# Attention: seven PSUM banks divided as four and three instead of three and two pairs

## The chip, the core and the metric

The kernel runs on one core of a Trainium2 chip. The metric is the device time of one execution in microseconds. Engines are named as the profile names them: PE is TensorE (matmul; PEld its weight loads), DVE is VectorE, ACT is ScalarE, POOL is GpSimd, SP is SyncE, which here issues most transfers. PSUM is the memory that PE writes: eight banks, each of 512 fp32 numbers per partition. DVE and ACT read it.

## The reference

The block is a chain of four layers with residuals on x of shape (2, 2048, 256): a neural memory, a product-key memory of experts, multi-head attention with low-rank projections, and the product-key memory again. The change touches only the attention:

```
Q = (x @ W_dq) @ W_uq ; K = (x @ W_dkv) @ W_uk ; V = (x @ W_dkv) @ W_uv     16 heads of width 16
scores = Q K^T / sqrt(16), causal (query sees keys at or before it), per batch and head
attn = softmax(scores) ; out = (attn @ V) @ W_o
```

So there are 2 x 16 = 32 heads over 2048 queries and keys, in fp32 accuracy.

## The kernel before, in words

The stages follow each other on the chip: memory, experts, projections, attention (`attention_units`), experts. Attention works in eight units of four heads. A unit has 4 query blocks of 512; for each block the key tiles of 128 up to the diagonal are gone through, one step (n, qb, kt) each: 4 + 8 + 12 + 16 = 40 steps per unit, 320 in all. The first 4 qb steps of a block are wide (512 queries); its last four lie on the diagonal and are narrow: 512, 384, 256 and 128 queries are left, and a mask is added by two small matmuls per head.

Two things are done in each step, for different query blocks.

*The scores and the values.* `scores(g, pair)` (line 2037) computes the transposed scores of step g for two heads, one matmul per head (line 2045), into a tile `p_s[pair]` of two PSUM banks; the four score matmuls of a step are called S0 to S3 here. Each has 50 rows: 48 of the split query and key, and two that bring in minus the maximum of the query's row. ACT then takes the exponential of both heads of a pair in one instruction (line 2106, `prob`). `weigh_values(g)` (line 2058) multiplies the exponentials with the values and with a column of ones, in fp32, for four heads into one bank `p_o`; this is called PV here. PE does PV of a step one step later.

*The maxima of later query blocks.* The row maximum must be known before the scores' two extra rows exist. `row_scores` (line 1991) computes a piece of untransposed scores (line 1998) into the next bank of a ring, `p_ring`, of `RING` = 3 banks; DVE takes the maximum of each piece (line 2125). A unit has 160 such pieces. Other work goes through the same ring: the maxima are turned and split (`turn_maxima`, `split_maxima`), and the output of a finished block is turned (`turn_output`) and divided by the sum on DVE (`normalise`). Everything that uses a ring bank is called a turn. `attention_plan` (line 1825) lays out by weights which turns stand in which step, some half a unit ahead of the scores that need them. In a middle unit the 40 steps hold, block by block, 5 7 2 1 | 5 5 5 4 4 3 3 2 | 4 6 4 4 4 7 6 6 6 5 3 2 | 4 6 5 4 5 6 5 5 4 4 5 5 4 3 3 1 turns, a few of them ("r") without a bank. Most pieces are 512 wide. From step 298 on, in the last unit, no maxima are left.

Each engine runs its instructions in order. PE's order in a step is (line 2075): S0, S1; the first third of the turns; S2, S3; the second third; PV of the step before; the last third. The waits that set the order around the change are these. PE's `scores(g, pair)` waits until the exponential of the same pair in the step before is done (line 2041), so that the pair's banks are free:

```python
above(pe, s["prob_ready"], 2 * g + pair - 1)
```

PE's `row_scores` waits until DVE has taken the piece that held the bank, `RING` turns ago (line 1994, `turn_taken`). ACT waits for the pair's scores (line 2103) and until PV of two steps ago has read the `prob` buffer. PV waits for both exponentials of its step (line 2058). After a block's last PV, ACT copies `p_o` out (line 2095). SP stores outputs and loads the units ahead; its waits hang on `pv_done`, `m_ready` and `ao_ready`, not on the semaphores that the change counts otherwise.

PSUM before: `p_s` 2 x 2 banks, `p_o` 1, `p_ring` 3: eight.

Of the kernel before, what the change touches and what calls it, by code (L numbers as in the profile page):

```python
# [9 lines left out]
P = 128  # L10
# [4 lines left out]
BLK = 512  # L15
# [5 lines left out]
ONE = 1  # L21
# [1501 lines left out]
HG = 4  # L1523
# [7 lines left out]
KS_ROWS = len(PAIRS) * DK  # L1531
M_ROWS = 2
M_SCALE = 1024.0
HALVES, HP = 2, HG // 2
HALF = P // HALVES
# [1 line left out]
NEG = -1e30  # L1537
UNIT = sum(STEP * qb + STEP for qb in range(QB))
LOAD_AT, LOAD_EVERY = 2, 2
RING = 3  # L1540
LEAD, CATCH_UP = 0.58, 1.6


# [333 lines left out]
def attention_units(nc, sem, unit, later, out_t, qk_dram, v_dram, ao_dram, ident):  # L1877
# [3 lines left out]
    with ExitStack() as ctx:  # L1881
        def sb(name, shape, dt=F32):
            return ctx.enter_context(nc.sbuf_tensor("at_" + name, shape, dt))

        def pb(name, shape):
            return ctx.enter_context(nc.psum_tensor("at_" + name, shape, F32))

        identb, mask_rows, mask_cols = unit.identb, unit.mask_rows, unit.mask_cols
        q = [unit.q0] + [sb(f"q{i}", [P, HP, SEQ], F16) for i in range(1, SLOTS)]
        k = [unit.k0] + [sb(f"k{i}", [P, HP, SEQ], F16) for i in range(1, SLOTS)]  # L1890
        v = [sb(f"v{i}", [P, QT, HG, VC]) for i in range(SLOTS)]
        prob = [sb(f"prob{i}", [P, HG, BLK]) for i in range(2)]
# [2 lines left out]
        recip = sb("recip", [P, STEP, HG])  # L1895
        ao = [sb(f"ao{i}", [P, STEP, GD]) for i in range(2)]
        gate = sb("gate", [P, 1])
        p_s = [pb(f"p_s{i}", [P, 2, BLK]) for i in range(2)]
        p_o = pb("p_o", [P, BLK])
        p_ring = [pb(f"p_ring{i}", [P, BLK]) for i in range(RING)]  # L1900
        names = ("turn_ready", "turn_taken", "row_max_ready", "m_steps", "m_ready",
                 "m_loaded", "s_ready", "prob_ready", "pv_done", "out_copied", "ao_steps", "ao_ready", "ones_set", "floor_set", "p_o_zero",
                 "row_zero")
        s = {n: sem("at_" + n) for n in names}
# [8 lines left out]
        def above(eng, what, value):  # L1913
            if value > 0:
                eng.wait_ge(what, ONE + value)
# [71 lines left out]
        @block.tensor  # L1987
        def _(pe):
            number = 0

            def row_scores(n, h, qt, kb):
                nonlocal number
                slot, bank = n % SLOTS, p_ring[number % RING]
                above(pe, s["turn_taken"], number - (RING - 1))
                cols = piece_columns(qt, kb)
                diagonal = kb == qt // STEP
                hp, at = h // HALVES, h % HALVES * HALF
                last = nc.tensor.matmul(bank[:, 0:cols], q[slot][at:at + KS_ROWS, hp, qt * P:(qt + 1) * P],  # L1998
                                        k[slot][at:at + KS_ROWS, hp, kb * BLK:kb * BLK + cols], start=True, stop=not diagonal)
                for i in range(2 if diagonal else 0):  # L2000
                    last = nc.tensor.matmul(bank[:, cols - P:cols], identb[i][at:at + HALF, :], mask_rows[i][at:at + HALF, :],
                                            start=False, stop=i == 1)
                last.then_inc(s["turn_ready"], 1)
                number += 1

            def turn_maxima(b):
                nonlocal number
                above(pe, s["turn_taken"], number - (RING - 1))
                pe.wait_ge(s["row_max_ready"], ONE + b + 1)
                nc.tensor.transpose(p_ring[number % RING][:, 0:P], row_max[:], ident[:]).then_inc(s["turn_ready"], 1)  # L2010
                number += 1

            def turn_output(b):
                nonlocal number
                bank = p_ring[number % RING]
                above(pe, s["turn_taken"], number - (RING - 1))
                pe.wait_ge(s["out_copied"], ONE + b + 1)
                for t in range(STEP):
                    last = nc.tensor.transpose(bank[:, t * P:(t + 1) * P], out_t[:, t * P:(t + 1) * P], ident[:])
                last.then_inc(s["turn_ready"], 1)  # L2020
                number += 1

            def take_turns(of_step):
                for turn in of_step:
                    if turn[0] == "o":
                        turn_output(turn[1])
                    elif turn[0] == "m":
                        turn_maxima(turn[1])
                    elif turn[0] == "max":
                        kind, n, h, qt, kb = turn  # L2030
                        if n and (h, qt, kb) == (0, 0, 0):
                            unit_loaded(pe, n)
                        if n == 0 and qt % STEP == 0 and (h, kb) == (0, 0):
                            pe.wait_ge(first_loaded[qt // STEP], ONE + 16 * (N_LOADS - 1))
                        row_scores(n, h, qt, kb)

            def scores(g, pair):
                n, qb, kt = steps[g]
                slot, off = n % SLOTS, P * max(0, kt - STEP * qb)

                above(pe, s["prob_ready"], 2 * g + pair - 1)
                diagonal = kt >= STEP * qb
                for j in range(HALVES):
                    at, end = j * HALF, j * HALF + KS_ROWS + M_ROWS
                    last = nc.tensor.matmul(p_s[pair][:, j, off:BLK], k[slot][at:end, pair, kt * P:(kt + 1) * P],  # L2045
                                            q[slot][at:end, pair, qb * BLK + off:(qb + 1) * BLK],
                                            start=True, stop=not diagonal)
                for i in range(2 if diagonal else 0):
                    for j in range(HALVES):
                        at = j * HALF  # L2050
                        last = nc.tensor.matmul(p_s[pair][:, j, off:off + P], identb[i][at:at + HALF, :], mask_cols[i][at:at + HALF, :],
                                                start=False, stop=i == 1)
                last.then_inc(s["s_ready"], 1)

            def weigh_values(g):
                n, qb, kt = steps[g]
                off = P * max(0, kt - STEP * qb)
                pe.wait_ge(s["prob_ready"], ONE + 2 * g + 2)
                if g == 0:
                    pe.wait_ge(v_loaded, ONE + 16)  # L2060
                if kt == 0:

                    above(pe, s["out_copied"], n * QB + qb)
                for h in range(HG):
                    last = nc.tensor.matmul(p_o[32 * h:32 * h + VC, off:BLK], v[n % SLOTS][:, kt, h, :], prob[g % 2][:, h, off:BLK],  # L2065
                                            start=kt == 0, stop=kt == STEP * qb + STEP - 1)
                last.then_inc(s["pv_done"], 1)

            pe.wait_ge(s["made"], ONE + 3)
            pe.wait_ge(unit.turned, ONE + 16 * 3 * HALVES)  # L2070
            take_turns(prologue)
            pe.wait_ge(unit.first_ones, ONE + 1)
            pe.wait_ge(s["ones_set"], ONE + SLOTS - 1)
            pe.wait_ge(s["p_o_zero"], ONE + 1)
            for g in range(NST):
                if steps[g][2] == 0:
                    pe.wait_ge(s["m_loaded"], ONE + (starts.index(g) + 1) * 16 * M_ROWS * HG)
                a, b = (len(turns[g]) + 1) // 3, (2 * len(turns[g]) + 1) // 3
                scores(g, 0)
                take_turns(turns[g][:a])  # L2080
                scores(g, 1)
                take_turns(turns[g][a:b])
                if g:
                    weigh_values(g - 1)
                take_turns(turns[g][b:])
            weigh_values(NST - 1)
            turn_output(len(ends) - 1)

        @block.scalar
        def _(act):  # L2090
            def copy_out(b):

                act.wait_ge(s["pv_done"], ONE + ends[b] + 1)
                above(act, s["ao_ready"], b)
                nc.scalar.copy(out_t[:], p_o[:]).then_inc(s["out_copied"], 1)

            for c in range(unit.BLOCKS, QB):
                unit.load_keys(act, c)
            for g in range(NST):
                n, qb, kt = steps[g]  # L2100
                off = P * max(0, kt - STEP * qb)
                for pair in range(2):
                    act.wait_ge(s["s_ready"], ONE + 2 * g + pair + 1)

                    above(act, s["pv_done"], g - 1)
                    nc.scalar.activation(prob[g % 2][:, 2 * pair:2 * pair + 2, off:BLK], p_s[pair][:, :, off:BLK],  # L2106
                                         ACT.Exp).then_inc(s["prob_ready"], 1)
                if g - 1 in ends:
                    copy_out(ends.index(g - 1))
            copy_out(len(ends) - 1)  # L2110
# [328 lines left out]
```

## Time and profile before

| | us |
|---|---|
| median of 3 runs (lowest, highest) | 3195.38 (3191.94, 3197.16) |
| the profiled execution's own time | 3194.25 |
| span of the profiled execution | 3192.5 |
| busy in the span: PE | 2999.3 (94%) |
| DVE | 2665.9 (84%) |
| ACT | 1635.7 (51%) |
| POOL | 707.9 (22%) |
| granted clock of TensorE, mean | 0.976 of full speed |
| row maxima, line 2125, 1280 instructions, DVE busy | 697.7 |
| exponentials, line 2106, 640 instructions, ACT busy | 544.8 |

Busy time is the time in which at least one instruction of the engine runs. Matmuls overlap each other in the records and their ends are modelled, so a busy PE is not a PE at its peak. The span starts with the first profiled instruction; the profiled execution's own time is 1.75 us longer than its span. The attention stage lies between 1325 and 2188 us of the span; the first unit's scores start at 1349, the other units follow at intervals of about 102.5 us from 1486.6 on, and the last unit ends at 2185.

### The profile page before, as it was taken

Reading aid. Unit: us, or ns where it says so; the run is one execution under the profiler, and the core shown is the slowest. Engines: PE = TensorE matmul, PEld = TensorE weight load, DVE = VectorE, ACT = ScalarE, POOL = GpSimd, SP = SyncE. Lnnn points to the kernel's source line nnn. Section 1 sums busy time; section 2 is a strip of 40 time slices with the busy share of each in tenths; the row PEclk is TensorE's granted clock in tenths of the full one; section 3 lists DMA queues with packets and bytes.
Section 4 is the critical chain, followed back from the end, with each engine's and each line's share of the span. In section 5 each row is a group of like instructions: output and inputs, shape, how many; then the busy total and the mean of one; then the engine's idle time right before and its main releaser. Section 6 shows DMA issues by size and latency. Waiting matters only on the chain. (4 is left out here: it accounts for less than half of the span.)

```text
span 3192.5 us, 93676 instructions
## 1 busy us (share of the span) xinstructions
PE 2999.3 (94%) x38914; PEld 2127.8 (67%) x38914; DVE 2665.9 (84%) x8916; ACT 1635.7 (51%) x2256; POOL 707.9 (22%) x353
## 2 busy tenths in 40 slices
PE   7997799999999998899999999998689999999998
PEld 6886578888888887523333333334478888888887
DVE  5658899898898996788899989984798989989895
ACT  4534545454544443346666666675454544444442
POOL 0000234333333332000000000000143433333333
PEclk9999999999999999789999999999899999999999
DMA  4216000000000002521011101005200000000000
GB/s 155 88 39 198 11 12 23 16 19 12 22 12 16 16 16 92 165 44 27 22 35 26 28 25 27 8 7 162 67 12 16 19 12 22 12 22 12 19 9 18
DMA packets 122078, 124.95 MB, mean 39 GB/s; under 512 B 29430, under 2 KB 109750, under 8 KB 121654
## 3 DMA queue, kind: packets, MB, share of 16 engines
q1 hardware_dynamic: 113174, 111.03, 11.5%
q10 hardware_dynamic: 8480, 7.93, 0.8%
q8 instruction: 307, 5.03, 0.7%
q14 instruction: 117, 0.96, 0.1%
HBM read 72.16 MB, written 46.40 MB: 37 GB/s over the span
## 5 line engine op out<-in xcount | busy, mean ns | idle before, releaser
L414 POOL TENSOR_TENSOR f_hidden<-f_weighted,f_hidden 128x1024 f16<-128x1024 f32 x256 | 612.1, 2391 | 1042.4 <-DVE f_x_w L781 961.0
L520 PE MATMUL f_p_hid<-f_xtc,kin_in 128*128 128x256 f16 x6144 | 757.0, 274 | 7.1 <-ACT f_hidden L625 7.1
L2125 DVE TENSOR_REDUCE at_part_max<-at_p_ring 128x1 f32<-128x512 f32 (+3 forms) x1280 | 697.7, 604 | 76.4 <-PE at_p_ring L1998 45.3
L531 PE MATMUL f_p_out<-kout_in,f_hidden 128*128 128x256 f16 x6144 | 750.6, 273 | 9.1 <-POOL f_hidden L414 9.1
L2106 ACT ACTIVATE at_prob<-at_p_s 128x1024 f32<-128x1024 f32 (+3 forms) x640 | 544.8, 896 | 292.9 <-PE at_p_s L2045 151.8
L531 PEld LDWEIGHTS f_p_out<-kout_in,f_hidden 128*128 128x128 f16 x6144 | 584.4, 98 | 126.9 <-POOL f_hidden L414 10.4
L625 ACT ACTIVATE f_hidden<-f_p_hid 128x512 f32<-128x512 f32 x512 | 304.4, 597 | 704.9 <-PE f_p_hid L520 703.3
L520 PEld LDWEIGHTS f_p_hid<-f_xtc,kin_in 128*128 128x128 f16 x6144 | 600.2, 98 | 86.5 <-ACT f_hidden L625 9.7
L1998 PE MATMUL at_p_ring<-at_k,at_q 48*128 48x512 f16 (+3 forms) x1280 | 399.2, 364 | 55.7 <-DVE at_part_max L2125 31.9
L630 ACT CAST f_hidden<-f_weighted 128x1024 f16<-128x1024 f32 x256 | 345.0, 1348 | 197.7 <-DVE f_weighted L791 197.4
L1998 PEld LDWEIGHTS at_p_ring<-at_k,at_q 48*128 48x128 f16 x1280 | 107.4, 94 | 418.2 <-DVE at_part_max L2125 357.0
L791 DVE TENSOR_TENSOR f_weighted<-f_hidden,f_p_route 128x1024 f32<-128x1024 f32 x256 | 312.4, 1220 | 47.9 <-PE f_p_route L507 44.8
L776 DVE TENSOR_TENSOR f_y_hot<-f_y_iota,f_yq 128x2048 f16<-128x2048 f16 x256 | 342.4, 1338 | 0.0
L2065 PE MATMUL at_p_o<-at_prob,at_v 128*17 128x512 f32 (+3 forms) x2560 | 301.6, 543 | 0.0
L2045 PE MATMUL at_p_s<-at_q,at_k 50*128 50x512 f16 (+3 forms) x1280 | 289.1, 353 | 4.1 <-ACT at_prob L2106 3.2
L507 PEld LDWEIGHTS f_p_route<-f_x_w,f_y_hot 64*128 64x128 f16 x16384 | 222.9, 93 | 83.6 <-issue 75.7
L507 PE MATMUL f_p_route<-f_x_w,f_y_hot 64*128 64x32 f16 x16384 | 247.6, 174 | 28.9 <-DVE f_weighted L791 21.1
L390 POOL IOTA f_rank_iota<- 128x64 uint16 x2 | 0.4, 208 | 1235.7 <-POOLq L2214 926.7
L485 PE MATMUL f_p_sim<-wct_in,row_slots 128*128 128x512 f16 x768 | 209.9, 389 | 22.5 <-POOL row_slots L406 17.4
L718 DVE FIND_INDEX8 f_top_key<-f_top,f_sim 128x8 uint16<-128x64 f32 x1024 | 200.7, 230 | 0.0
L781 DVE TENSOR_TENSOR f_x_w<-f_hot,f_shares 128x1024 f16<-128x1024 f16 x256 | 176.3, 689 | 0.0
L691 DVE MAX8 f_top<-f_sim 128x8 f32<-128x64 f32 x1024 | 138.5, 214 | 10.3 <-issue 7.9
(269 smaller groups left out, 3367.2 us busy)
## 6 DMA issues: line engine op xcount, KB each, us to landing
x<-f_ln_y SPq DMA_DIRECT2D x32, 256.0 KB, 2.8
xt<-f_ln_xt SPq DMA_DIRECT2D x32, 256.0 KB, 3.6
f_xt_in<-xt SPq DMA_DIRECT2D x32, 256.0 KB, 2.7
f_xres<-x SPq DMA_DIRECT2D x32, 256.0 KB, 3.0
at_q<-qk SPq DMA_DIRECT2D x42, 128.0 KB, 2.8
at_k<-qk SPq DMA_DIRECT2D x42, 128.0 KB, 3.0
row_slots<-in_L_attn_a_x SPq DMA_DIRECT2D x18, 256.0 KB, 3.1
v<-ap_v SPq DMA_DIRECT2D x8, 544.0 KB, 3.4
```

Of the source, the lines that this page charges most:

```text
L414: nc.gpsimd.tensor_tensor(lo, weighted[s % WR], hi, ALU.subtract).then_inc(lo_ready, 1)
L507: last = nc.tensor.matmul(p_route[:, u, t, :], y_hot[at:at + HK, s % HR, t // PAIR, :, t % PAIR], x_w[at:at + HK, s % HR, half, t // PAIR, ...
L520: last = nc.tensor.matmul(p_hid[g % 2][:, xp % 2, :], kin_t[:, a, dh, xp * P:(xp + 1) * P], xt[slot][:, b, dh, :], start=i % 6 == 0, stop= ...
L531: last = nc.tensor.matmul(p_out[:, u, :], parts[slot][:, xp, u * P:(u + 1) * P, a], kout[:, b, xp, :], start=g == 0 and i == 0, stop=xp == ...
L625: nc.scalar.activation(hidden[slot][:, 2 * g:2 * g + 2, :], p_hid[g % 2][:], ACT.Gelu, scale=1.0 / E_SCALE).then_inc(gelu_ready, 1)
L630: nc.scalar.copy(hi, weighted[s % WR]).then_inc(hi_ready, 1)
L776: nc.vector.tensor_tensor(y_hot[:, s % HR, :, :, :], y_iota[:].unsqueeze(1).to_broadcast(tall), tokens(yq[slot], tall), ALU.is_equal)
L791: nc.vector.tensor_tensor(weighted[s % WR], h, p_route[:].rearrange("p u t x -> p x u t"), ALU.mult).then_inc(routed, 1)
L1998: last = nc.tensor.matmul(bank[:, 0:cols], q[slot][at:at + KS_ROWS, hp, qt * P:(qt + 1) * P], k[slot][at:at + KS_ROWS, hp, kb * BLK:kb * B ...
L2065: last = nc.tensor.matmul(p_o[32 * h:32 * h + VC, off:BLK], v[n % SLOTS][:, kt, h, :], prob[g % 2][:, h, off:BLK], start=kt == 0, stop=kt ...
L2106: nc.scalar.activation(prob[g % 2][:, 2 * pair:2 * pair + 2, off:BLK], p_s[pair][:, :, off:BLK], ACT.Exp).then_inc(s["prob_ready"], 1)
L2125: nc.vector.reduce_max(part_max[qb][:, row, kb:kb + 1], one[:, 0:cols], axis=AX.X).then_inc(s["turn_taken"], 1)
```

## The change

The seven banks are divided otherwise: `RING` becomes 4, and the scores get a ring of their own of `S_RING` = 3 banks, one head per bank, in place of two tiles of two banks. The heads of all steps are numbered through (`order` = 4 g + head), and head `order` uses bank `order % 3`. Each score matmul has its own wait: head `order` may start when the exponential of head `order - 3` is done. Each head's scores have their own signal, and ACT takes one exponential per head (up to 128x512) in place of one per pair (up to 128x1024): 1280 in place of 640. In the narrow steps the mask matmuls of a pair stand behind both score matmuls of the pair, as before. PV waits for four exponentials in place of two. The number of matmuls, their shapes and the plan of turns stay.

```diff
--- before.py
+++ after.py
@@ -1537,7 +1537,7 @@
 NEG = -1e30
 UNIT = sum(STEP * qb + STEP for qb in range(QB))
 LOAD_AT, LOAD_EVERY = 2, 2
-RING = 3
+RING, S_RING = 4, 3
 LEAD, CATCH_UP = 0.58, 1.6
 
 
@@ -1895,7 +1895,7 @@
         recip = sb("recip", [P, STEP, HG])
         ao = [sb(f"ao{i}", [P, STEP, GD]) for i in range(2)]
         gate = sb("gate", [P, 1])
-        p_s = [pb(f"p_s{i}", [P, 2, BLK]) for i in range(2)]
+        p_s = [pb(f"p_s{i}", [P, BLK]) for i in range(S_RING)]
         p_o = pb("p_o", [P, BLK])
         p_ring = [pb(f"p_ring{i}", [P, BLK]) for i in range(RING)]
         names = ("turn_ready", "turn_taken", "row_max_ready", "m_steps", "m_ready",
@@ -2038,24 +2038,28 @@
                 n, qb, kt = steps[g]
                 slot, off = n % SLOTS, P * max(0, kt - STEP * qb)
 
-                above(pe, s["prob_ready"], 2 * g + pair - 1)
                 diagonal = kt >= STEP * qb
                 for j in range(HALVES):
-                    at, end = j * HALF, j * HALF + KS_ROWS + M_ROWS
-                    last = nc.tensor.matmul(p_s[pair][:, j, off:BLK], k[slot][at:end, pair, kt * P:(kt + 1) * P],
+                    order = HG * g + HALVES * pair + j
+                    above(pe, s["prob_ready"], order - (S_RING - 1))
+                    at, end, bank = j * HALF, j * HALF + KS_ROWS + M_ROWS, p_s[order % S_RING]
+                    last = nc.tensor.matmul(bank[:, off:BLK], k[slot][at:end, pair, kt * P:(kt + 1) * P],
                                             q[slot][at:end, pair, qb * BLK + off:(qb + 1) * BLK],
                                             start=True, stop=not diagonal)
+                    if not diagonal:
+                        last.then_inc(s["s_ready"], 1)
                 for i in range(2 if diagonal else 0):
                     for j in range(HALVES):
-                        at = j * HALF
-                        last = nc.tensor.matmul(p_s[pair][:, j, off:off + P], identb[i][at:at + HALF, :], mask_cols[i][at:at + HALF, :],
+                        at, bank = j * HALF, p_s[(HG * g + HALVES * pair + j) % S_RING]
+                        last = nc.tensor.matmul(bank[:, off:off + P], identb[i][at:at + HALF, :], mask_cols[i][at:at + HALF, :],
                                                 start=False, stop=i == 1)
-                last.then_inc(s["s_ready"], 1)
+                        if i == 1:
+                            last.then_inc(s["s_ready"], 1)
 
             def weigh_values(g):
                 n, qb, kt = steps[g]
                 off = P * max(0, kt - STEP * qb)
-                pe.wait_ge(s["prob_ready"], ONE + 2 * g + 2)
+                pe.wait_ge(s["prob_ready"], ONE + HG * (g + 1))
                 if g == 0:
                     pe.wait_ge(v_loaded, ONE + 16)
                 if kt == 0:
@@ -2099,11 +2103,11 @@
             for g in range(NST):
                 n, qb, kt = steps[g]
                 off = P * max(0, kt - STEP * qb)
-                for pair in range(2):
-                    act.wait_ge(s["s_ready"], ONE + 2 * g + pair + 1)
-
-                    above(act, s["pv_done"], g - 1)
-                    nc.scalar.activation(prob[g % 2][:, 2 * pair:2 * pair + 2, off:BLK], p_s[pair][:, :, off:BLK],
+                for h in range(HG):
+                    act.wait_ge(s["s_ready"], ONE + HG * g + h + 1)
+                    if h == 0:
+                        above(act, s["pv_done"], g - 1)
+                    nc.scalar.activation(prob[g % 2][:, h, off:BLK], p_s[(HG * g + h) % S_RING][:, off:BLK],
                                          ACT.Exp).then_inc(s["prob_ready"], 1)
                 if g - 1 in ends:
                     copy_out(ends.index(g - 1))
```

## Rows read from the trace of the kernel before

**Rows 1.** Busy time by stretch: start:end, length, each engine's busy us (instructions), clock, DMA.

```profile
core 0: us, PE busy (x) PEld busy (x) DVE busy (x) ACT busy (x) POOL busy (x), PEclk, DMA share, GB/s
1349.20:1486.40 137.20, 126.47 (x989) 44.02 (x986) 119.38 (x240) 71.19 (x83) 0.00 (x0) 0.86 0.16 35
1794.15:1896.68 102.53, 96.69 (x920) 35.59 (x917) 92.34 (x189) 69.49 (x84) 0.00 (x0) 1.00 0.11 28
1814.82:1824.14 9.32, 9.19 (x120) 4.13 (x117) 8.60 (x16) 6.38 (x10) 0.00 (x0) 1.00 0.16 46
1824.14:1851.01 26.87, 25.55 (x230) 9.56 (x228) 24.18 (x55) 18.26 (x20) 0.00 (x0) 1.00 0.11 26
1851.01:1855.97 4.96, 4.94 (x74) 2.45 (x69) 4.79 (x10) 2.95 (x6) 0.00 (x0) 1.00 0.01 2
1855.97:1888.69 32.72, 30.09 (x233) 8.86 (x231) 29.21 (x59) 22.88 (x24) 0.00 (x0) 1.00 0.11 31
1888.69:1908.49 19.80, 18.44 (x225) 8.21 (x220) 17.03 (x35) 12.44 (x19) 0.00 (x0) 1.00 0.09 22
1908.49:1917.35 8.86, 8.49 (x57) 2.39 (x58) 8.53 (x18) 6.58 (x8) 0.00 (x0) 1.00 0.13 31
2143.00:2185.10 42.10, 37.81 (x355) 9.96 (x351) 3.44 (x10) 39.12 (x48) 0.00 (x0) 1.00 0.14 42
```

**Rows 2.** What line 2125's engine waited for, whole span: releaser, us, times.

```profile
  PE at_p_ring L1998: 45.3, 100
  PE at_p_ring L2001: 21.6, 53
```

**Rows 3.** Waits of one unit, 1794 to 1896.5: us in total, times, longest.

```profile
PEld at_p_ring L1998 <- DVE at_part_max L2125: 44.4, 77, 0.9
DVE at_part_max L2125 <- PE at_p_ring L1998: 5.4, 13, 0.7
```

**Rows 4.** Groups by form, same unit: busy us, mean ns | idle before us.

```profile
L2125 DVE TENSOR_REDUCE at_part_max<-at_p_ring 128x1 f32<-128x512 f32 x113 | 71.8, 684 | 6.8 <-PE at_p_ring L1998 5.1 <-PE at_p_ring L2001 0.9
L2106 ACT ACTIVATE at_prob<-at_p_s 128x1024 f32<-128x1024 f32 x56 | 54.8, 1025 | 22.9 <-PE at_p_s L2045 18.3 <-PE at_p_s L2051 4.3
...
L2106 ACT ACTIVATE at_prob<-at_p_s 128x512 f32<-128x512 f32 x8 | 4.3, 594 | 4.8 <-PE at_p_s L2051 4.8
...
L2106 ACT ACTIVATE at_prob<-at_p_s 128x256 f32<-128x256 f32 x8 | 2.6, 381 | 2.8 <-PE at_p_s L2051 2.8
```

**Rows 5.** Timeline of PE, then ACT, across two wide steps: start, us, instructions.

```profile
1832.08 1.05 PE L2065 MATMUL at_p_o<-at_prob,at_v 128*17 128x512 f32 x8
1833.07 0.39 PE L1998 MATMUL at_p_ring<-at_k,at_q 48*128 48x512 f16 x1
1833.08 0.60 PE L2045 MATMUL at_p_s<-at_q,at_k 50*128 50x512 f16 x2
1833.30 0.38 PE L1998 MATMUL at_p_ring<-at_k,at_q 48*128 48x512 f16 x1
1833.52 0.38 PE L2045 MATMUL at_p_s<-at_q,at_k 50*128 50x512 f16 x2
...
1833.72 1.02 ACT L2106 ACTIVATE at_prob<-at_p_s 128x1024 f32<-128x1024 f32 x1 [0.40 <-PE at_p_s L2045]
```

**Rows 6.** Timeline of a narrow step, 128 queries left.

```profile
1821.09 0.23 PE L2045 MATMUL at_p_s<-at_q,at_k 50*128 50x128 f16 x1
...
1821.43 0.27 PE L2045 MATMUL at_p_s<-at_q,at_k 50*128 50x128 f16 x2
...
1821.63 0.66 ACT L2106 ACTIVATE at_prob<-at_p_s 128x256 f32<-128x256 f32 x2 [0.52 <-PE at_p_s L2051]
```

**Rows 7.** Timeline of wide steps in the last stretch, without maxima.

```profile
2162.41 6.66 ACT L2106 ACTIVATE at_prob<-at_p_s 128x1024 f32<-128x1024 f32 x7
...
2162.90 1.05 PE L2065 MATMUL at_p_o<-at_prob,at_v 128*17 128x512 f32 x8
...
2164.41 0.10 PEld L2045 LDWEIGHTS at_p_s<-at_q,at_k 50*128 50x128 f16 x2 [0.43 <-ACT at_prob L2106]
2164.73 0.13 PEld L2065 LDWEIGHTS at_p_o<-at_prob,at_v 128*17 128x17 f32 x8 [0.23 <-issue]
```

## The prediction

> **What bounds the kernel now.** I read the busy time by stretches first, to see which engine is full in the attention stage and whether it is full everywhere; then the waits of one unit; then the durations of each form; last the timeline of single steps. In a middle unit of 102.53 us VectorE is busy 92.34, TensorE 96.69 (its ends are modelled), ScalarE 69.49 [rows 1]. VectorE's 10.2 us without work are what a better ring of row maxima could give back in a unit. Over the stage its reductions waited 45.3 + 21.6 = 66.9 us for TensorE's row scores [rows 2]. TensorE in its turn waits for VectorE to free a bank of that ring: 44.4 us over 77 times in the unit, 0.58 us each (a weight load's wait, so some of it lies beside a running matmul), and VectorE waits 5.4 us for plain row scores [rows 3]. So the two hold each other up, each near its limit, and ScalarE has room. In the last 42.10 us of the stage no row maxima are left: VectorE is busy 3.44, ScalarE 39.12 [rows 1].
>
> **More exponentials.** 640 of them become 1280, of half the width. One of 128x1024 takes 1025 ns, one of 128x512 takes 594 [rows 4]. At most an added instruction costs 2 x 594 - 1025 = 163 ns. The least comes from overlap: seven wide ones in a row span 6.66 us [rows 7], so six of them pass in (6.66 - 1.02) / 6 = 0.94 us each, 0.09 less than one lasts; with the same overlap a narrow one passes in 0.51, and two add 0.07 to 0.94. That is 80 x 0.07 to 0.16 = 6 to 13 us more per unit, 75 to 83 of 102.5. I cost it at nothing: ScalarE stays below VectorE. Per step it needs 4 x 0.51 = 2.0 us, below every wide step that follows.
>
> **The third bank against the fourth head.** Call the four score matmuls of a step S0 to S3, their exponentials e0 to e3. Before, S2 and S3 wait only for work of the step before. After, with three banks in turn, S3 takes the bank of S0 of the same step and waits for e0 of that step. TensorE is in order: behind S3 stand the next row scores, the value product PV, and S0 of the next step. Between S0 and S3 stand only S1, S2 and a third of the row scores. So every step gets a round trip S0, e0, S3.
> Its length in a wide step: S0 starts at 1833.08 and is done 0.39 later; the exponential behind the scores starts 1833.72, 0.04 to 0.05 after the last of them ended [rows 5], so 0.43. e0 takes 0.59 [rows 4]. From an exponential's end to TensorE's next weight load I take 0.05: the second of the seven ends at 2162.41 + 0.94 + 1.02 = 2164.37, the load starts 2164.41 [rows 7]. S3 starts 1.07 after S0; now it starts at 0.44 (1833.08 to 1833.52) [rows 5]. Then come 0.32 to PV (2164.41 to 2164.73 [rows 7]), 0.21 more with row scores between, and 0.99 from PV to the next S0 (1832.08 to 1833.07 [rows 5]), 0.22 more with a second row score behind PV (1833.08 to 1833.30). A wide step thus can't be shorter than 1.07 + 0.53 + 0.99 = 2.59, call it 2.60, with four turns, and 2.82 with five or six; without the round trip it could go down to 1.97.
> In the narrow (diagonal) steps the second mask of a head closes its bank. At 128 columns S0 starts 1821.09, S2 and S3 0.34 to 0.40 later, the pair's exponentials at 1821.63 [rows 6]. e0 alone starts some 0.06 earlier and lasts 594 - 3 x 107 = 0.27 (107 = half of 594 - 381 [rows 4]), so S3 starts 0.4 later than now. Each further 128 columns add 0.11 to e0 and 0.05 to S0, less the room that S3 now leaves: I take 0.4, 0.5, 0.55 and 0.6 for the four widths.
>
> **Fourth ring bank.** TensorE can put one more row score (0.6 us of VectorE's work; 684 ns each with overlap [rows 4]) ahead of PV and of S3's wait. What that is worth has two ends: nothing, where TensorE's own chain sets the step; all of VectorE's idle time, where VectorE does. A stretch then lasts the longer of VectorE's busy time and TensorE's chain.
>
> **By stretches of a unit**, from 1814.82 us on [rows 1]:
> - Unit steps 8 to 12 (9.32 us, VectorE busy 8.60): four narrow steps, 0.6 + 0.55 + 0.5 + 0.4 = 2.05, of which some of VectorE's 0.7 us idle hides 0.2: +1.9.
> - 13 to 21 (26.87, VectorE 24.18): the first as now (4.26, its output turn is late anyway), three of four turns 7.8, five of five or more 14.1: 26.2, so -0.6.
> - 22 to 24 (4.96): 0.5 + 0.4, and 0.1 for the wide one: +1.0.
> - 25 to 35 (32.72, VectorE 29.21): 3 x 2.60 + 8 x 2.82, and 1.2 for the output turn: 31.6, so -1.1.
> - 36 to 39 and 0 to 4 (19.80): 2.05 + 0.6 + 0.5 + 0.4 and 0.2 for step 4; step 1 has seven turns and is late already: 3.75, of which I let idle VectorE time hide 0.75: +3.0.
> - 5 to 7 (8.86, VectorE 8.53): 0.
>
> Together +4.2 per unit. Units 1 to 6: 25. Unit 0 lasts 137.20 us with VectorE busy 119.38 [rows 1]; its six to ten turns per step hold S3 back already, I take half, 2. The last unit's part with maxima: 3. Its last 42.10 us: ten wide steps that last 1.83 now (2162.90 to 2164.73 [rows 7]) or a little more need 0.43 + 0.59 + 0.05 + 0.32 + 0.99 = 2.38, 10 x 0.52 = 5; the narrow ones and two others 5: 10. Sum: 25 + 2 + 3 + 10 = 40 us. The profiled execution took 3194.25, so 3234; the median of the runs is 1.1 above it: 3235.
>
> **Rivals.**
> (a) The round trip is paid in full and the ring gives nothing back. Then the narrow steps cost their full 7.5 us per unit and the nine wide steps of four turns 0.2 each: 9.5 per unit, 57 in units 1 to 6, 4 in unit 0, 6 + 10 in the last: 77, 3272. For it: TensorE is busy 9.19 of 9.32 in steps 8 to 12. Against it: VectorE's gaps before plain row scores [rows 3].
> (b) The other side: the ring decides. TensorE's ring waits of 0.58 us [rows 3] are as long as S3's delay of 0.63, so S3 may wait when TensorE would have waited anyway. It decides if that holds in the narrow steps too, and then VectorE gets back half of its 66.9 us [rows 2], 33, less the last stretch's 10: 3172. Against it: in the narrow steps with one to three turns hardly a ring wait is left to hide behind. The Trainium skill (Perfetto Trace Analysis, Optimization Strategy) reads a repeated gap on the engine that should be full as too little PSUM for the next tile; by it the fourth bank is the cure. The trace agrees as far as VectorE's gaps go, but the bank is taken from a ring that has no such gap now.
> (c) TensorE's clock falls. Unit 0 ran at a granted 0.86, the middle unit at 1.00 [rows 1], so the stage can stand at 1.2 GHz in part. At 0.86, 0.28 of the time is at the low level; about 1.9 of a wide step's 2.6 us is TensorE's, so 0.3 per step and 280 steps: 85 more, 3320. Against it: the last stretch, with small gaps in every step, kept 1.00. The Trainium skill (TensorE: Matmul & The Clock Gate, A second HAM failure mode: psum-queue depth-cycling) tells of a kernel whose cycling through PSUM banks with short TensorE pauses in every iteration made the clock swing; by that rule S3's pause is such a one.
> (d) Gain and loss cancel: 3195.
>
> **How the numbers follow.** Forecast 0.60 (its own range 3215 to 3255), (a) 0.15, (b) 0.12, (c) 0.05, (d) 0.08. Slower by over 0.2% (6 us, about what a measurement of this kernel tells from no change) is 0.60 + 0.15 + 0.05 = 0.80; within it (d), 0.08; faster (b), 0.12. The range runs from 3185, short of (b)'s time, to 3290, past (a)'s: it leaves out (c), most of (b) and the edges.
>
> **What would show it.** In the changed trace S3 starts 1.05 to 1.1 us after S0 in wide steps, and TensorE's largest new wait is the scores' for the exponential, in nearly every one of 320 steps. The last stretch's wide steps last 2.38 us. A middle unit lasts 106 to 107 us; VectorE's idle time grows in the narrow steps and shrinks in steps 25 to 35. ScalarE's exponentials are 1280 of 0.59 or less and it stays under 0.85 busy. The prediction is wrong if S3 is no later than now, if ScalarE works without a pause through wide steps, or if the clock in the middle units leaves 1.00.

## The result and the profile after

The changed kernel takes 3247.01 us (median of 3 runs, 3246.13 to 3247.70) against 3195.38: a ratio of 1.0157, 95% interval 1.0139 to 1.0174. It is slower, by 1.6%. The profiled execution's span grew from 3192.5 to 3245.2 us, by 52.7. All of it lies in the attention stage, but not evenly: unit 0 became 7.7 us shorter (137.3 to 129.6, from its first score matmul to that of the next unit), each of the units 1 to 6 became 6.9 longer (102.53 to 109.44), together 41.5, and the last unit 18.6 longer (83.3 to 101.9). The stages before and after moved by less than 1.5 us each.

Busy time by stretch of the changed kernel, columns as in [rows 1]; unit 0, a middle unit, its six stretches (unit steps 8 to 12, 13 to 21, 22 to 24, 25 to 35, 36 to 4, 5 to 7), and ten wide steps of the last stretch (steps 306 to 315):

```profile
1350.70:1480.20 129.50, 116.09 (x990) 41.09 (x986) 118.19 (x241) 75.95 (x163) 0.00 (x0) 0.95 0.17 37
1808.60:1918.00 109.40, 97.04 (x920) 34.23 (x917) 92.89 (x189) 75.59 (x164) 0.00 (x0) 1.00 0.10 26
1830.66:1842.45 11.79, 10.26 (x122) 3.92 (x118) 9.09 (x17) 7.66 (x20) 0.00 (x0) 1.00 0.12 35
1842.45:1869.86 27.41, 24.61 (x230) 8.96 (x228) 24.12 (x55) 19.29 (x39) 0.00 (x0) 1.00 0.10 25
1869.86:1875.87 6.01, 5.33 (x74) 2.20 (x69) 4.96 (x10) 3.86 (x12) 0.00 (x0) 1.00 0.10 31
1875.87:1907.90 32.03, 28.64 (x233) 8.78 (x231) 28.61 (x59) 23.52 (x46) 0.00 (x0) 1.00 0.10 26
1907.90:1930.66 22.76, 19.85 (x225) 8.02 (x221) 17.85 (x37) 14.19 (x37) 0.00 (x0) 1.00 0.08 19
1930.66:1940.10 9.44, 8.40 (x61) 2.40 (x57) 8.30 (x17) 7.09 (x15) 0.00 (x0) 1.00 0.13 29
...
2206.55:2230.33 23.78, 19.05 (x125) 4.06 (x122) 0.04 (x1) 20.54 (x40) 0.00 (x0) 1.00 0.24 73
```

The work of VectorE and TensorE is the same (92.89 against 92.34 us, and 97.04 against 96.69, in the unit), and both are less full than before, since it now lies in 109.40 us instead of 102.53. ScalarE's busy time in the unit went up by 6.1 us, to 75.59, and it is far from full. So the added time is waiting. Step by step (from each step's first score matmul to the next step's), the 16 narrow steps of a middle unit hold 6.1 of the 6.9 us and the 24 wide ones 0.8. The waits of the same unit (us in total, times, longest), against [rows 3]:

```profile
PEld at_p_ring L1998 <- DVE at_part_max L2129: 26.9, 36, 0.9
PEld at_p_s L2046 <- ACT at_prob L2110: 26.4, 40, 1.0
...
PE at_p_s L2046 <- ACT at_prob L2110: 11.8, 35, 0.6
DVE at_part_max L2129 <- PE at_p_ring L1998: 9.1, 20, 1.0
```

The second and third line, a score matmul that waits for an exponential, are new but for one wait of 0.2 us, and their 40 and 35 times are about one per step of the unit. TensorE's wait for the ring, the first line, fell from 44.4 to 26.9. Only about half of that is the fourth ring bank's: in the kernel with three and three banks below, a unit at full clock has 36.1 us of it, since S3's new wait comes first. VectorE nevertheless waits longer for row scores, 9.1 instead of 5.4; over the whole stage, against [rows 2] (releaser, us, times):

```profile
  PE at_p_ring L1998: 67.5, 144
  PE at_p_ring L2001: 38.9, 96
```

The wait itself is plainest in the last stretch. Timeline of the changed kernel, two wide steps without row maxima, against [rows 7]:

```profile
2216.06 0.60 PE L2046 MATMUL at_p_s<-at_q,at_k 50*128 50x512 f16 x3
2216.49 2.06 ACT L2110 ACTIVATE at_prob<-at_p_s 128x512 f32<-128x512 f32 x4 [0.31 <-PE at_p_s L2046]
...
2217.14 0.39 PE L2046 MATMUL at_p_s<-at_q,at_k 50*128 50x512 f16 x1 [0.47 <-ACT at_prob L2110]
2217.45 0.13 PEld L2069 LDWEIGHTS at_p_o<-at_prob,at_v 128*17 128x17 f32 x8 [0.23 <-issue]
...
2218.44 0.60 PE L2046 MATMUL at_p_s<-at_q,at_k 50*128 50x512 f16 x3
```

Three score matmuls follow each other at once, S0 to S2. The fourth, S3, comes 1.08 us after S0 (2216.06 to 2217.14), when e0, which began at 2216.49, is done. PV follows 0.31 later, the next S0 another 0.99: 2.38 us per step, where the kernel before took 1.83 to 1.90. ScalarE's four exponentials pass in 2.06 us and then ScalarE waits 0.31.

### The profile page after: what moved, and what is told of

Its sections match the earlier page's. It is cut to its first block and busy times, and to the rows that moved or that the text cites. A ratio compares the mean times of both kernels' runs of the same rounds, so it can differ in the third digit from the quotient of the medians.

```text
span 3245.2 us, 93998 instructions
## 1 busy us (share of the span) xinstructions
PE 3000.5 (92%) x38914; PEld 2119.4 (65%) x38914; DVE 2667.2 (82%) x8916; ACT 1684.2 (52%) x2896; POOL 707.4 (22%) x353
## 3 DMA queue, kind: packets, MB, share of 16 engines
q1 hardware_dynamic: 113174, 111.03, 11.3%
## 5 line engine op out<-in xcount | busy, mean ns | idle before, releaser
L2110 ACT ACTIVATE at_prob<-at_p_s 128x512 f32<-128x512 f32 (+3 forms) x1280 | 594.4, 539 | 295.7 <-PE at_p_s L2046 151.0
L520 PEld LDWEIGHTS f_p_hid<-f_xtc,kin_in 128*128 128x128 f16 x6144 | 600.3, 98 | 86.3 <-ACT f_hidden L625 10.1
L2046 PE MATMUL at_p_s<-at_q,at_k 50*128 50x512 f16 (+3 forms) x1280 | 356.2, 351 | 96.0 <-ACT at_prob L2110 93.0
L1998 PE MATMUL at_p_ring<-at_k,at_q 48*128 48x512 f16 (+3 forms) x1280 | 360.8, 359 | 16.6 <-PEq L1615 7.7
L1998 PEld LDWEIGHTS at_p_ring<-at_k,at_q 48*128 48x128 f16 x1280 | 94.6, 94 | 265.5 <-DVE at_part_max L2129 230.6
L2046 PEld LDWEIGHTS at_p_s<-at_q,at_k 50*128 50x128 f16 x1280 | 99.3, 93 | 245.7 <-ACT at_prob L2110 223.9
```

Source lines behind the costliest of these rows:

```text
L520: last = nc.tensor.matmul(p_hid[g % 2][:, xp % 2, :], kin_t[:, a, dh, xp * P:(xp + 1) * P], xt[slot][:, b, dh, :], start=i % 6 == 0, stop= ...
L2046: last = nc.tensor.matmul(bank[:, off:BLK], k[slot][at:end, pair, kt * P:(kt + 1) * P], q[slot][at:end, pair, qb * BLK + off:(qb + 1) * BL ...
L2110: nc.scalar.activation(prob[g % 2][:, h, off:BLK], p_s[(HG * g + h) % S_RING][:, off:BLK], ACT.Exp).then_inc(s["prob_ready"], 1)
```

## The experiments

The theory: the loss is the round trip S0, e0, S3, and the fourth ring bank gives a part of it back. Rivals: the added exponentials and signals cost the time; ScalarE's total work sets the pace; the ring or the clock alone made unit 0 shorter.

**Four score banks, three ring banks.** The bank goes to the other side; one head and one exponential each stay.

```diff
-RING, S_RING = 4, 3
+RING, S_RING = 3, 4
```

> The changed kernel with the banks divided the other way: four score banks, three ring banks, still one head and one exponential each. Head k now waits for the exponential of head k-4, that is of the step before. Round-trip theory (the loss comes from S3 waiting for e0 of its own step): S3 is back at about 0.45 us after S0 in wide steps without ring waits, a middle unit lasts 102 to 103 us, the last stretch's wide steps 1.95 to 2.05 (four exponentials at 0.49 to 0.51), unit 0 about 137, the total 3190 to 3205. Rival (the 640 added exponentials and signals cost the time): a middle unit stays at 107 or more and the total at 3235 or more.

Measured: 3200.79 us, a ratio to the kernel before of 1.0013 (1.0004 to 1.0023). Unit 0, a middle unit and ten wide steps of the last stretch:

```profile
1352.07:1489.28 137.21, 126.70 (x990) 44.11 (x988) 119.47 (x240) 75.64 (x163) 0.00 (x0) 0.86 0.15 34
1796.84:1899.34 102.50, 96.68 (x920) 35.67 (x917) 92.32 (x189) 74.18 (x164) 0.00 (x0) 1.00 0.11 28
2164.45:2184.20 19.75, 19.20 (x126) 4.01 (x122) 0.00 (x0) 19.11 (x40) 0.00 (x0) 0.97 0.29 88
```

The middle unit is the old one to within 0.03 us [rows 1], with its 160 narrow exponentials and their signals in it. They cost nothing there. They cost 3 us in the last unit (86.3 against 83.3), where ScalarE is nearly full (19.11 of 19.75 us): 1.98 per wide step. The first rival falls. The loss is the fourth score bank's.

**Three score banks, three ring banks.** One bank is unused; against the changed kernel this is the ring bank's worth.

```diff
-RING, S_RING = 4, 3
+RING, S_RING = 3, 3
```

> The changed kernel with three score banks and three ring banks, one PSUM bank unused: the fourth ring bank's worth by itself. If the ring bank gives back what the prediction said (some 2 to 5 us per unit) and made unit 0 shorter, a middle unit lasts 111 to 115 us against 109.45 of the changed kernel, unit 0 is back at 137 or more against 129.6, the last 42 us stretch's steps stay at 2.38, and the total is 3270 to 3295. Rival (unit 0 became shorter for another reason, the split exponentials or the clock by itself; the ring bank is worth little): unit 0 stays near 130, units within 1 us of 109.45, total 3247 to 3258.

Measured: 3318.80 us, 1.0374 (1.0353 to 1.0395) of the kernel before. Unit 0, a middle unit at full clock, and the last stretch's ten wide steps:

```profile
1352.52:1496.01 143.49, 129.88 (x988) 44.99 (x987) 120.31 (x240) 76.50 (x163) 0.00 (x0) 0.85 0.14 32
1729.66:1843.01 113.35, 100.69 (x920) 35.12 (x918) 93.80 (x189) 75.82 (x164) 0.00 (x0) 1.00 0.09 25
2263.99:2300.66 36.67, 34.06 (x126) 3.80 (x122) 0.00 (x0) 20.65 (x40) 0.00 (x0) 0.50 0.15 47
```

At full clock the unit lasts 113.35. So the two halves of the change are measured apart: the fourth score bank's loss costs 113.35 - 102.50 = 10.8 us per unit, and the fourth ring bank gives back 113.35 - 109.44 = 3.9. By kind of step, the ring bank gives back 3.2 us in the wide steps and 0.7 in the narrow ones. Its worth beside four score banks was not measured. Unit 0 with three ring banks is at 143.5: its shortening comes with the ring bank, and with a granted clock of 0.95 instead of 0.85. The total is above the range that was written down, and the clock accounts for it: three units ran at a granted 0.94 (118.8 us), and the ten wide steps at 1.2 GHz throughout, 3.67 us each. That is 3 x 5.4 + 12.9 = 29 us, without which the total would be about 3290. In these ten steps no ring turn is left, and their instructions are the changed kernel's, which ran at 2.4 GHz and 2.38.

**An exponential twice, on and off the round trip.** In both, one exponential of a step is computed twice, first into a spare tile; only the place differs. The lines are head 0's; the control has `h == 1`.

```diff
+                    if h == 0:
+                        nc.scalar.activation(spare[g % 2][:, off:BLK], p_s[(HG * g + h) % S_RING][:, off:BLK], ACT.Exp)
                     nc.scalar.activation(prob[g % 2][:, h, off:BLK], p_s[(HG * g + h) % S_RING][:, off:BLK],
                                          ACT.Exp).then_inc(s["prob_ready"], 1)
```

> The changed kernel with the exponential of head 0 of every step computed twice (the first time into a spare tile), and its signal after the second. Round-trip theory: S0, e0, S3 grows by one back-to-back exponential, 0.49 us wide: wide steps of the last stretch 2.38 + 0.49 = 2.87, S3 at 1.56 after S0, middle units 120 to 128 us, total 3330 to 3400. Rival (ScalarE's total work sets the pace): the same time as with head 1 twice.

> The control: the exponential of head 1 computed twice, the same added work on ScalarE, but not between S0 and S3. Round-trip theory: S3 stays at 1.07 after S0; wide steps of the last stretch stay between 2.38 and 2.5 (five exponentials at 0.49 are 2.45), middle units within 3 us of 109.45, total 3247 to 3275. Rival (ScalarE's total work sets the pace): the same as with head 0 twice, 60 us or more above the changed kernel.

Measured, one run each: 3442.28 us with head 0 twice, 3284.27 with head 1 twice. Timelines of TensorE and ScalarE with head 0 twice, at full clock:

```profile
2382.50 0.60 PE L2047 MATMUL at_p_s<-at_q,at_k 50*128 50x512 f16 x3
2384.06 0.39 PE L2047 MATMUL at_p_s<-at_q,at_k 50*128 50x512 f16 x1 [0.96 <-ACT at_prob L2113]
2384.38 1.05 PE L2070 MATMUL at_p_o<-at_prob,at_v 128*17 128x512 f32 x8
2385.36 0.39 PE L2047 MATMUL at_p_s<-at_q,at_k 50*128 50x512 f16 x2
...
2382.92 0.60 ACT L2112 ACTIVATE at_spare<-at_p_s 128x512 f32<-128x512 f32 x1 [0.31 <-PE at_p_s L2047]
```

S3 stands at 1.56 instead of 1.08 after S0 and the step lasts 2.86 instead of 2.38: 0.48 each, one narrow exponential. The unit steps 8 to 12 at full clock, head 0 twice and, in the second fence, head 1 twice:

```profile
1931.61:1945.19 13.58, 10.25 (x120) 3.92 (x117) 9.00 (x16) 9.46 (x25) 0.00 (x0) 1.00 0.10 31
```

```profile
1836.81:1848.69 11.88, 10.35 (x122) 4.01 (x118) 9.19 (x17) 9.13 (x25) 0.00 (x0) 1.00 0.12 35
...
1701.80:1812.68 110.88, 98.53 (x920) 34.37 (x916) 93.35 (x189) 91.36 (x204) 0.00 (x0) 1.00 0.10 26
2225.88:2262.55 36.67, 34.05 (x126) 3.79 (x122) 0.00 (x0) 25.55 (x50) 0.00 (x0) 0.50 0.15 47
```

The same work on ScalarE (9.46 and 9.13 us there) makes these steps 1.79 us longer than the changed kernel's 11.79 in one place and 0.09 in the other; the control's one unit at full clock is 1.4 longer with ScalarE at 91.36. ScalarE's total doesn't set the pace. Both totals were above what was written down. With the control, the ten wide steps ran at 0.50, 3.67 each instead of 2.38; without these 12.9 us it would be at 3271, inside. With head 0 twice all units were above the 120 to 128 us written down (129.4 to 136.6 for the units 1 to 6), and none ran at full clock (0.89 to 0.96), so how long such a unit is at full clock stays open.

**S3's wait filled.** Only TensorE's order changes; each head's masks stand behind its own score matmul.

```diff
...
-                scores(g, 0)
+                score(g, 0)
+                score(g, 1)
                 take_turns(turns[g][:a])
-                scores(g, 1)
+                score(g, 2)
                 take_turns(turns[g][a:b])
+                score(g, 3)
                 if g:
                     weigh_values(g - 1)
                 take_turns(turns[g][b:])
```

> The changed kernel with TensorE's order in a step changed: S0, S1, first third of the turns, S2, second third, then S3, PV, last third; the masks of a head stand right behind its score matmul. S3's wait is thus filled with row scores instead of standing ahead of them. Round-trip theory: a wide step of four turns needs 1.07 + 0.32 + 0.99 = 2.38 and up to 0.22 more where S0 stands behind a row score of its own half, against 2.60 to 2.9 of the changed kernel; a middle unit 102 to 107 us, the last stretch's steps unchanged at 2.38, total 3195 to 3235. Rival (TensorE's sum of work and VectorE's ring set the pace, not the place of the wait): a middle unit 108 to 110, total 3240 to 3250.

Measured: 3220.22 us, 1.0077 (1.0058 to 1.0097) of the kernel before. A middle unit at full clock, and the ten wide steps:

```profile
1795.26:1899.19 103.93, 98.19 (x920) 37.41 (x917) 91.25 (x188) 74.84 (x164) 0.00 (x0) 1.00 0.10 28
2179.27:2203.26 23.99, 19.29 (x124) 4.07 (x121) 0.00 (x0) 20.54 (x40) 0.00 (x0) 0.99 0.21 68
```

109.44 became 103.93, as written down, by the middle third of the turns changing places with one wait; the units at 0.95 to 0.98 took 105.4 to 108.8. Of the 5.5 us, 3.0 lie in the wide steps, which have no masks, so there the turns alone did it; 2.5 lie in the narrow steps, where the masks' new place may have helped. The place of the wait, not the sum of work, made the unit long. The ten wide steps of the last stretch, the second line, have no turns to fill the wait with and stay at 2.38 each but for the first.

**All turns between S1 and S3.** As above, with a = half of the turns before S2, the others behind it, none behind PV.

> The same, with all turns of a step between S1 and S3 (half before S2, half behind it) and none behind PV, so that S0 of the next step follows PV at once. Round-trip theory: wide steps of four turns at 2.4 (VectorE's 4 x 0.6), a middle unit 98 to 104 us, last stretch's steps 2.38, total 3170 to 3215. Rival (the ring runs dry during S3 and PV when no row score stands behind PV): a middle unit 106 or more.

Measured: 3231.42 us, 1.0107 (1.0082 to 1.0132): worse than the order above, and outside what was written down. A middle unit, its steps 25 to 35, and its steps 36 to 4:

```profile
1807.54:1913.44 105.90, 100.96 (x920) 37.32 (x917) 91.48 (x188) 76.36 (x164) 0.00 (x0) 0.97 0.10 27
...
1874.09:1904.94 30.85, 29.17 (x233) 9.20 (x229) 29.00 (x61) 24.28 (x47) 0.00 (x0) 1.00 0.10 26
1904.94:1928.60 23.66, 22.74 (x225) 9.67 (x221) 16.73 (x34) 14.05 (x37) 0.00 (x0) 0.86 0.07 18
```

Steps with four turns were 2.38 us and steps 25 to 35 fell to 30.85 (32.72 before the change, 32.03 after it), VectorE busy 29.00 of it. The loss is in steps 36 to 4. There unit step 1, with seven turns, one of them the turning of the maxima and one an output, took 6.99 us against 4.33 in the changed kernel: S3 and PV stand behind turns that wait for VectorE, and the granted clock of the stretch fell to 0.86. How much of it is the clock was not measured apart. A ring run dry behind PV, the rival that was written down, doesn't show in steps 25 to 35, where VectorE is nearly full.

**Ring banks lent to the scores at the end.** As the last kernel, and from step 300 on five score banks and two for the output turns.

```diff
+TAIL = 300
...
+        TURNS, HEADS = sum(banked), HG * TAIL
...
+        kept, lent = [0, 1], [2, 3]
...
+        def score_bank(order):
+            if order < HEADS:
+                return order % S_RING
+            wide = list(range(S_RING)) + [S_RING + i for i in lent]
+            return wide[(order - HEADS) % len(wide)]
```

> The same as the kernel with all turns between S1 and S3, and from step 300 on, where no maxima are left, two of the four ring banks are lent to the scores (five score banks, two for the output turns). Round-trip theory: the last stretch's wide steps fall from 2.38 to 1.95 to 2.05, where four exponentials at 0.49 set the pace, the stretch becomes 8 to 10 us shorter, nothing else changes. Rival (the last stretch is slow because of the added exponentials): it stays at 2.38.

Measured: 3216.84 us, 1.0067 (1.0043 to 1.0092). Ten wide steps of the last stretch:

```profile
2183.63:2203.05 19.42, 18.52 (x124) 3.31 (x121) 0.00 (x0) 18.78 (x40) 0.00 (x0) 0.97 0.26 85
```

1.94 per step instead of 2.38, with ScalarE busy 18.78 of 19.42 us: the slow last stretch is the score ring's, and what remains is the exponentials. From step 300 to the last exponential it is 7.7 us shorter (37.3 against 45.0), a little less than the 8 to 10 written down.

**The bank changes sides.** One head and one exponential each; the seventh bank is chosen by the step, each use waits for the bank's last user. The first kernel has it with the ring in unit 0 only, the second also in unit steps 24 to 35 of the units 1 to 6, where all turns stand between S1 and S3. The first two added lines are the first kernel's, the next two the second's.

```diff
-RING, S_RING = 4, 3
+SHARED_TO_RING = lambda g: g < 40
+FILLED = lambda g: False
...
+SHARED_TO_RING = lambda g: g < 40 or 24 <= g % 40 <= 35 and g < 280
+FILLED = lambda g: 40 <= g < 280 and 24 <= g % 40 <= 35
...
+                if x[0] == "s":
+                    place("s", x[1], [0, 1, 2] if to_ring else [0, 1, 2, 6])
+                elif x[0] not in ("r", "v"):
+                    place("t", n_turns, [3, 4, 5, 6] if to_ring else [3, 4, 5])
```

> One head and one exponential each throughout, but the seventh bank changes sides: with the ring (four ring banks, three score banks) in unit 0, with the scores (three and four) from unit 1 on; each use waits for the bank's last user. TensorE's order of turns and PV is the changed kernel's. If the fourth ring bank is what made unit 0 shorter and the fourth score bank what keeps the other units at 102.5: unit 0 129 to 132 us, units 1 to 6 102.5, the last unit 86 to 87, total 3186 to 3196. Rival (unit 0 was shorter by chance of the clock): unit 0 at 137, total 3198 to 3203.

> The same, and in units 1 to 6 the bank is with the ring in unit steps 24 to 35 as well, where VectorE is the fuller engine, and there all turns stand between S1 and S3 (the order that took these steps from 32.73 to 30.84 us when it stood everywhere). If stretches add up: a middle unit 100 to 101.5 us, total 3172 to 3188. Rival (what a stretch gains is lost at its borders, since VectorE's backlog only moves): a middle unit 102 to 103.5, total as with the bank in unit 0 alone or above.

Measured: the first 3202.32 us, 1.0011 (1.0002 to 1.0020), a miss; the second 3188.00, 0.9966 (0.9954 to 0.9978), faster by 0.3% than the kernel before (3197.07, measured beside it). Unit 0 and two middle units of the first:

```profile
1347.29:1480.51 133.22, 122.14 (x991) 43.75 (x987) 118.78 (x241) 75.73 (x163) 0.00 (x0) 0.89 0.15 36
1584.82:1687.60 102.78, 96.96 (x920) 36.00 (x917) 92.43 (x189) 74.15 (x164) 0.00 (x0) 1.00 0.10 28
1791.87:1900.32 108.45, 102.81 (x921) 37.10 (x917) 92.84 (x189) 74.19 (x164) 0.00 (x0) 0.94 0.10 26
```

Unit 0 is shorter than 137 here too, but by 4 us and not by the 5 to 8 written down, and at a granted 0.89. Four of the six middle units ran at 0.94 to 0.98, up to 6 us longer, which took it back; why their clock fell and that of the kernel with four score banks throughout didn't is not shown. Unit 0, a middle unit and its steps 25 to 35 of the second:

```profile
1350.72:1479.79 129.07, 117.05 (x990) 42.38 (x987) 118.21 (x241) 75.44 (x163) 0.00 (x0) 0.95 0.18 38
1888.96:1989.58 100.62, 95.78 (x920) 36.22 (x917) 91.89 (x189) 74.34 (x164) 0.00 (x0) 1.00 0.11 28
1850.42:1881.22 30.80, 28.94 (x232) 9.15 (x229) 28.95 (x61) 24.00 (x46) 0.00 (x0) 1.00 0.12 32
```

What the stretch gained (32.72 to 30.80) is all in the unit (102.53 to 100.62): the gain adds up and isn't lost at the borders. Two of the six middle units were longer, 102.2 at 0.98 and 105.7 at 0.94. The bank and the order came together here, so their shares are not told apart.

## Why the prediction held, and where it was off

The forecast was 3235 (3185 to 3290), slower; measured 3247. Its likeliest case happened, by its mechanism, with three terms off. The errors cancel in part: the units 1 to 6 and the last unit cost 22 us more than foretold, and unit 0 gave 9.7 back. That the total is only 12 us off is luck to that extent.

| step of the prediction | foretold | measured |
|---|---|---|
| S3 after the step's first score matmul, wide step | 1.07 us | 1.07 to 1.08 in the last stretch; 1.06 to 1.56 in a middle unit |
| wide step without maxima | 2.38 us | 2.38 |
| unit steps 8 to 12 | +1.9 | +2.5 |
| 13 to 21 | -0.6 | +0.5 |
| 22 to 24 | +1.0 | +1.05 |
| 25 to 35 | -1.1 | -0.7 |
| 36 to 4 | +3.0 | +3.0 |
| 5 to 7 | 0 | +0.6 |
| a unit | +4.2 | +6.9 |
| unit 0 | +2 | -7.7 |
| last unit | +13 | +18.6 |

*Right.* The 640 added exponentials were costed at nothing beside the rest, and with four score banks they are free in a middle unit (102.50); they add 4.7 us there to ScalarE's busy time, and 6.1 in the changed kernel, where 6 to 13 was foretold. The round trip's length, from rows of the kernel before, came out to the hundredth, and so did the last stretch's step. The narrow steps 8 to 11, worked out one by one, are 0.43 to 0.70 longer where 0.4 to 0.6 was foretold; those beside many turns vary more (0.02 in step 20, 0.79 in step 0). VectorE's idle time grew in the narrow steps (steps 8 to 12: 0.7 to 2.7 us). That it shrinks in steps 25 to 35 hardly came about: 3.4 us after 3.5.

*Mis-sized: the wide steps.* The step that failed is the floor of a wide step, 2.60 with four turns, taken for what the step will be, and with it the rule that a stretch lasts the longer of VectorE's busy time and TensorE's chain. The three four-turn steps 14 to 16 took 2.61, 2.87 and 2.82. The steps 17 to 21, of five to seven turns, took 15.1 us together where 14.1 was foretold, 15.5 before. So a middle unit took 109.44 us, and not the 106 to 107 that was named as a sign. Timeline of the changed kernel at the second of the steps 14 to 16, TensorE and then ScalarE:

```profile
1849.03 0.33 PE L1998 MATMUL at_p_ring<-at_k,at_q 48*128 48x384 f16 x1
1849.05 0.39 PE L2046 MATMUL at_p_s<-at_q,at_k 50*128 50x512 f16 x1
...
1849.32 0.38 PE L2046 MATMUL at_p_s<-at_q,at_k 50*128 50x512 f16 x1
...
1850.39 0.39 PE L2046 MATMUL at_p_s<-at_q,at_k 50*128 50x512 f16 x1 [0.47 <-ACT at_prob L2110]
...
1849.73 1.08 ACT L2110 ACTIVATE at_prob<-at_p_s 128x512 f32<-128x512 f32 x2 [0.81 <-PE at_p_s L2046]
```

The row score behind PV (1849.03) is on S0's half of the rows here. The score matmul that starts with it must be S1, on the other half; S0 is the one at 1849.32, since ScalarE, idle for 0.81 us, starts 0.41 after that one and not after the first. S3 then stands 1.07 behind S0 and 1.34 behind the first. Whether the turn behind PV is on S0's half changes with the plan of turns, and the prediction gave the 0.22 only to steps with two turns there. Where no turn stands behind PV, as in the kernel with all turns between S1 and S3, the four-turn steps lasted 2.38. The other part, the larger one in steps 13 to 21: VectorE idles 27.41 - 24.12 = 3.3 us there, more than the 2.7 before, so it didn't smooth TensorE's steps over a stretch as the prediction had let it.

Measured apart, the round trip costs 10.8 us per unit and the ring bank returns 3.9. My sum stood for a cost of 9.5 (rival (a)'s "paid in full") less 5.3. So the cost was low by 1.3 and the return high by 1.4. (Its own terms for the 9.5, 7.5 and 9 x 0.2, add up to 9.3.)

*Wrong: unit 0.* The prediction took half of a small loss; the unit became 7.7 us shorter. VectorE idles less in it: 137.20 - 119.38 = 17.8 us before [rows 1], 129.50 - 118.19 = 11.3 after. But the granted clock also rose, from 0.86 to 0.95, and the gain lies in the first 22 steps, where it differs; in the last 18, at full clock in both kernels, unit 0 is 1.9 us longer. The kernels with four ring banks in unit 0 and the old split of turns, head 0's exponential twice aside, have it at 129 to 133 us and 0.89 to 0.95, those with three ring banks at 137 to 143 and 0.85 to 0.86; four ring banks with all turns between S1 and S3 are at 139.4 and 0.85. Two kernels show what the clock alone is worth: the two in which the bank changes sides have the same instructions in unit 0, which took 133.22 us at 0.89 in the first and 129.07 at 0.95 in the second. At that rate the step from 0.86 to 0.95 is worth some 6 us (an estimate from these two), most of the 7.7. Why the clock goes with the bank stays open.

*Last unit:* its last 42 us as foretold (steps 299 to 318 are 10.5 us longer), its part with maxima +8 instead of +3, by the same terms as the other units, and by one step (13) of 5.5 us instead of 4.0, at which the clock fell for a while.

*Rivals.* (a), the round trip paid in full with nothing back, is too hard by the 3.9 us of the ring. (b), the wait hidden behind the ring's own waits, falls as a whole: S3 stands later than before in 34 of the 40 steps of a unit, the narrow ones with few turns among them. It holds in the other six (steps 1, 21, 29 to 31 and 35), where S3 is no later. (c), the clock: not in the changed kernel's middle units, which stayed at 1.00, but its neighbours show how near it was: the kernel with three and three banks had units at 0.94 and ten wide steps at 0.50. The Trainium skill (TensorE: Matmul & The Clock Gate, A second HAM failure mode: psum-queue depth-cycling) tells of a kernel that cycled through PSUM banks in each iteration, in which TensorE's short pauses between groups of matmuls made the clock swing. The traces agree with it only in part: S3's pause stands in every step of six units that kept 1.00 here, and a middle unit at 0.94 also came with four score banks, without that pause (the first kernel in which the bank changes sides).

## What to carry to other kernels

When a ring has fewer buffers than a loop step has uses, look for the use that waits for one of the same step, and work out that round trip from rows: start to start of producer and consumer, the consumer's time, the way back. What isn't filled with other work between the two uses is lost in every step; moving independent work there gave back 5.5 of the 6.9 us per unit at full clock here, without another buffer. A buffer that two rings could use need not belong to one of them: giving it to whichever is short in a stretch, together with the order that fills the wait there, is what beat both kernels.

## What the runs showed of the hardware

TensorE's two clock levels can each hold under the same instructions. The last stretch with three score banks ran its wide steps at 2.38 us with a granted 1.00 (2.4 GHz) in the changed kernel, and at 3.67 with 0.50 (1.2 GHz) in the kernel with three and three banks and in the control, and the level stayed low for the stretch. In both, the step just before, with an output turn in it, took 4.5 to 4.8 us, against 3.67 in the changed kernel. That doesn't decide it: with S3's wait filled this step also took 4.5 us, and the ten steps behind it ran at 0.99. What decides which level holds stays open.

A score matmul on one half of TensorE's rows started 0.27 us before an earlier one on the other half that stood behind a row score (1849.05 and 1849.32). Which is which follows from the plan, by which the turn behind PV is on S0's half there. The trace has signals of score matmuls at 1849.71 and 1849.75, both after the later starter's end (1849.32 + 0.38 = 1849.70) and none at the end of the earlier one (1849.05 + 0.39 = 1849.44); S0's exponential began at 1849.73.

Narrow exponentials in a row pass one per 0.49 us (four in 2.06) though each lasts 0.59. Two wide ones in a row took 1.94 in the kernel before, so halving them costs 0.12 us per four; over a unit that is the 74.18 - 69.49 = 4.7 us of the kernel with four score banks.
